# Decoder layer: attention products with the values as weights in four column tiles, softmax scaled before the product

## The chip, the cores and the metric

One Trainium2 chip, one of its cores. The metric is device time in microseconds (us). Each number of the trace is in us from the first instruction of one profiled execution.

## What is computed

One decoder layer over x of 8 batches x 256 rows x 256 channels, float32: windowed self-attention with 16 heads of 16 channels, cross-attention to 77 context rows, and a mixture of 32 experts with the best 4 per row; each of the three is added to its input and normalised. The change touches the first of them:

```python
scores = jnp.einsum('bhsd,bhtd->bhst', q, k) * SCALE
scores = scores + _window_mask(S)[None, None]      # row i sees rows i-63 .. i
weights = jax.nn.softmax(scores, axis=-1)
out = jnp.einsum('bhst,bhtd->bhsd', weights, v)
out = jnp.transpose(out, (0, 2, 1, 3)).reshape(B, S, D_MODEL)
return out @ W_out
```

## The kernel before

Five engines each run one queue, written out by hand and tied by semaphores. The queues go through rounds, one for each batch b: attention of batch b (`att`), projections of batch b+1 (`front`), the rest of attention and the cross-attention of batch b-1 (`tail`), expert choice of batch b-2 (`late`). Rounds 0, 1, 2 and 7 are written out, 3 to 6 are one loop; rounds 8 and 9 hold only tail and late work. After them the experts run over tiles of rows sorted by expert, and a last stage adds the four parts of each row and normalises.

Attention of a batch is 8 groups, g = 0 to 7. A group is a block of 64 queries (qb = g // 2) and half of the heads (r = g % 2): four pairs of heads. The two heads of a pair lie one above the other in the 128 partitions, 64 queries each. Block 0 sees 64 keys, the others 128. Per group:

1. TensorE `score` (two groups at once): bfloat16 mask into the bank (L635), then the score matmuls (L644), with the contraction over 64 rows in two row tiles.
2. VectorE `soft_max` (L1152): the negated maximum of each pair's row.
3. ScalarE `exps` (L947): four exponentials from the bank into `pb`.
4. TensorE `turn_probs` (L654): four transposes of `pb` into `bank_t`; ScalarE `probs_copy` (L955) brings them to `pt`.
5. TensorE `attend` (L669): four matmuls with `pt` (128 columns) as weights and 33 moving columns, the values of both heads of the pair and a column of ones. Each float32 matmul shows as two passes in the trace.
6. VectorE `normalise`: a reciprocal of the column of sums (L1161) and two products (L1168) from `bank_o` into `att`.

When the 8 groups of a batch are done, `tail_at` (L696) transposes `att` by four, ScalarE evicts it to `att_t` (L959), and `tail_op` (L621) multiplies by W_out. VectorE then adds the residual (L1205) and makes the first LayerNorm.

Order of TensorE's queue in a round, by groups and jobs: score 2 and 3, turn 0, xt, attend 7 of b-1, turn 1, q, attend 0, **at**, score 4 and 5, turn 2, attend 1, **op**, x2t, turn 3, attend 2, lg, score 6 and 7, turn 4, attend 3, x1t, turn 5, k, attend 4, cs, turn 6, attend 5, score 0 and 1 of b+1, rk, p2t, turn 7, v, attend 6, co. (xt, q, k, v: projections of b+1; op, x1t, cs, p2t, co: tail; x2t, lg, rk: late.)

GpSimd sets up constants and then only issues indirect DMAs: in `scatter` (L525), 8 for each batch, rows to their experts' places, as soon as VectorE has made the batch's slots (L1314). VectorE's `best_experts` of one batch waits until the scatters of the batches before it have landed.

## Time and profile before

| | us |
|---|---|
| median of 3 runs | 503.25 (501.29 to 503.67) |
| profiled execution, its own time | 503.18 |
| its span, first to last instruction | 501.4 |
| busy: TensorE matmul / weight load | 393.5 / 330.6 |
| busy: VectorE / ScalarE / GpSimd | 315.8 / 215.5 / 164.5 |

Time runs from launch to end, the span only from the first to the last instruction of the profile. The rounds fill the span to about 320 us, the experts to about 470, the last stage the rest. PE is TensorE's matmuls, PEld its weight loads, DVE VectorE, ACT ScalarE, POOL GpSimd, SP the queue that issues most DMAs. A matmul's recorded length holds its latency too; how far apart matmuls start is the better measure of what one costs.

### The profile page before, as it was taken

The numbers are of one execution on the slowest core, as the hardware profiler recorded it, in microseconds if no ns is written. First come the engines' busy times: TensorE is split into PE (matmuls) and PEld (weight loads), VectorE is DVE, ScalarE is ACT, GpSimd is POOL, SyncE is SP. The second block draws the span as 40 slices with busy tenths as digits, with TensorE's granted clock in tenths as the row PEclk, the third lists the DMA queues.
The fourth block names the chain that finished last, engine by engine and source line by source line (L and its number), as shares of the span: only waits on it lengthen the run. The fifth ranks groups of instructions, "written<-read, shape, count | busy, mean of one in ns | idle before, by whom it ended". The sixth has DMA issues, their size and how long they took to land.

```text
span 501.4 us, 10097 instructions
## 1 busy us (share of the span) xinstructions
PE 393.5 (78%) x2811; PEld 330.6 (66%) x2833; DVE 315.8 (63%) x938; ACT 215.5 (43%) x660; POOL 164.5 (33%) x190
## 2 busy tenths in 40 slices
PE   5799799999999999999999864039989989883000
PEld 4567686788888888888878753039878768772000
DVE  3334344469768687776867654617868767773296
ACT  1242254356654656546546221116555545450026
POOL 6000000000411405023060416416777777777000
PEclk9899799999999999999989565559999999998555
DMA  6302213212625344153535102154665566640794
GB/s 166 102 31 69 80 34 86 83 34 63 191 65 149 108 114 155 48 152 95 134 110 148 53 33 74 64 150 127 203 187 181 171 187 191 184 137 0 282 407 149
DMA packets 60933, 62.65 MB, mean 125 GB/s; under 512 B 16521, under 2 KB 54758, under 8 KB 60907
## 3 DMA queue, kind: packets, MB, share of 16 engines
q1 hardware_dynamic: 53227, 45.46, 31.4%
q0 software_dynamic: 7680, 16.87, 9.4%
q8 instruction: 13, 0.21, 0.2%
q14 instruction: 13, 0.11, 0.1%
HBM read 35.94 MB, written 27.36 MB: 126 GB/s over the span
## 4 chain that ended last, share of the span: by engine, by line
PE 50%; DVE 20%; DMA 10%; issue 10%; POOL 4%; ACT 2%; SPq 2%; POOLq 1%; DVEq 0%; ACTq 0%
PE bank_o L669 9%; PE bank_m L621 6%; PE bank_s L644 6%; PE bank_t L654 4%; PE bank_m L612 4%; PE bank_m L922 3%; POOL parts L536 3%; PE bank_s L902 3%; DMA parts<-qx,xs 2%; PE bank_m L913 2%; DVE mx L1152 2%; PE bank_m L735 2%; PE bank_s L635 2%; DVE att L1168 2%; PE bank_t L913 2%
## 5 line engine op out<-in xcount | busy, mean ns | idle before, releaser
L525 POOL DMA_INDIRECT rows<-xs,slot x56 | 54.1, 966 | 248.5 <-issue 134.1
L947 ACT ACTIVATE pb<-bank_s,mx 128x128 f32<-128x128 f32 (+1 forms) x256 | 69.8, 363 | 36.4 <-DVE mx L1152 30.2
L669 PEld LDWEIGHTS bank_o<-vw,pt 128*128 128x128 f32 (+1 forms) x512 | 66.1, 198 | 18.1 <-issue 15.8
L669 PE MATMUL bank_o<-vw,pt 128*128 128x33 f32 (+1 forms) x512 | 68.0, 278 | 9.9 <-DVE att L1168 7.5
L955 ACT ACTIVATE pt<-bank_t 128x512 f32<-128x512 f32 (+1 forms) x64 | 38.3, 598 | 65.2 <-PE bank_t L654 65.1
L1152 DVE TENSOR_REDUCE mx<-bank_s 128x4 f32<-128x512 f32 (+1 forms) x64 | 39.5, 618 | 25.4 <-PE bank_s L644 24.3
L536 POOL DMA_INDIRECT parts<-qx,xs x48 | 47.4, 987 | 14.6 <-issue 12.5
L644 PEld LDWEIGHTS bank_s<-kt,qx 64*128 64x128 f32 x512 | 33.7, 199 | 13.8 <-issue 12.8
L654 PE MATMUL bank_t<-ident,pb 128*128 128x128 f32 (+1 forms) x256 | 41.0, 284 | 0.3 <-ACT pt L955 0.3
L644 PE MATMUL bank_s<-kt,qx 64*128 64x128 f32 (+1 forms) x512 | 39.7, 296 | 0.8 <-DMA qx<-qt 0.8
L1068 ACT ACTIVATE xt<-keys_sb 128x256 f32 x48 | 19.6, 408 | 44.5 <-PE bank_t L913 32.8
L612 PE MATMUL bank_m<-xt,wqkv_sb 128*128 128x256 f32 x128 | 32.3, 397 | 1.6 <-ACT qt L977 0.8
L1068 ACT ACTIVATE qt<-keys_sb 128x256 f32 x48 | 19.6, 409 | 30.0 <-PE bank_m L913 28.7
L1168 DVE TENSOR_TENSOR att<-bank_o,rs 64x64 f32<-64x64 f32 x128 | 28.5, 222 | 5.9 <-PE bank_m L696 1.4
L654 PEld LDWEIGHTS bank_t<-ident,pb 128*128 128x128 f32 (+1 forms) x256 | 28.8, 140 | 4.7 <-issue 1.2
L536 POOL DMA_INDIRECT parts<-qx,xg x24 | 23.7, 988 | 19.8 <-DVE qx L1483 13.4
L612 PEld LDWEIGHTS bank_m<-xt,wqkv_sb 128*128 128x128 f32 x128 | 24.2, 199 | 5.6 <-issue 2.6
L1483 DVE SCALAR_TENSOR_TENSOR qx<-bank_m,xs 128x256 f32<-128x256 f32 x48 | 21.0, 480 | 10.2 <-PE bank_m L922 9.6
L1466 DVE COPY x1t<-bank_s 128x512 f32<-128x512 f32 x24 | 16.5, 688 | 16.3 <-PE bank_s L902 16.2
L913 PE MATMUL bank_t<-x1t,xt 128*128 128x128 f32 x192 | 26.2, 281 | 0.0
L536 POOL DMA_INDIRECT parts<-qx,wqkv_sb x24 | 23.7, 986 | 7.3 <-issue 6.4
L1161 DVE RECIPROCAL rs<-bank_o 128x4 f32<-128x4 f32 x64 | 11.3, 177 | 22.7 <-PE bank_o L669 22.7
(207 smaller groups left out, 774.2 us busy)
## 6 DMA issues: line engine op xcount, KB each, us to landing
xs<-rows SPq DMA_DIRECT2D x48, 129.0 KB, 2.3
rows<-pad_rows SPq DMA_DIRECT2D x8, 516.0 KB, 6.9
keys_sb<-in_L_ffn_keys SPq DMA_DIRECT2D x16, 256.0 KB, 3.3
values_sb<-in_L_ffn_values SPq DMA_DIRECT2D x8, 512.0 KB, 5.8
keys_sb<-parts SPq DMA_DIRECT2D x8, 512.0 KB, 7.1
values_sb<-parts SPq DMA_DIRECT2D x8, 512.0 KB, 12.8
xg<-rows SPq DMA_DIRECT2D x24, 129.0 KB
wqkv_sb<-rows SPq DMA_DIRECT2D x24, 129.0 KB
```

Source lines behind the costliest of these rows:

```text
L525: pool.indirect_dma_start(rows_dram, bass.IndirectOffsetOnAxis(ap=slot_of(b)[:, n:n + 1], axis=0), xs_of(b)[:, t, k, :], None).then_inc(sc ...
L536: pool.indirect_dma_start(parts_dram, bass.IndirectOffsetOnAxis(ap=xg[k][:, j, D:D + 1].bitcast(U32), axis=0), yb[k % RING][:, j, :], None ...
L612: last = pe.matmul(job_bank[job][:, c * S:c * S + S], weights(k, c), src[:, k, :], start=(k == 0), stop=(k == DC - 1))
L644: last = pe.matmul(banks[r][:, at:at + kw], qx[f, c * NQ + qb, 2 * a:2 * a + 2, :].rearrange("p h q -> p (h q)"), kt[f, c, k0:k0 + kw], st ...
L654: last = pe.transpose(bank_t[0:kw, a * P:a * P + P], pb[BANK_AT[g]][:, a * kw:a * kw + kw], ident[:])
L669: last = pe.matmul(bank_o[:, a * VC:a * VC + VC], pt[g % 2][0:kw, a * P:a * P + P], vw[0:kw, window, a // 2 * GP + 2 * r + a % 2, :], star ...
L913: last = pe.matmul(bank_h[u][:, j * P:j * P + P], expert_keys[u][:].rearrange("p j (c f) -> p j c f", c=DC)[:, j, c, :], xgt[u][:, j, c, : ...
L947: ins = act.activation(pb[u][:, f], bank_s[u][:, f], ACT.Exp, bias=mx[u][:, a:a + 1])
L955: act.activation(pt[g % 2][0:kw, :], bank_t[0:kw, :], ACT.Copy).then_inc(pt_done, 1)
L1068: act.activation(expert_keys[k % 2][:, j, :], keys_sb[:, bass.ds(e, 1), :, :].rearrange("p a c f -> p (a c f)"), ACT.Copy)
L1152: dve.tensor_reduce(mx[u][:], bank_s[u][:, 0:GP * kw].rearrange("p (a j) -> p a j", a=GP), AX.X, ALU.max, negate=True).then_inc(mx_done, 1)
L1168: dve.tensor_tensor(out=a4[q], in0=o3[q, :, h * DH:h * DH + DH].rearrange("p (c a) d -> p c a d", c=DC), in1=rs[g % 2][q].rearrange("p (c ...
```

## The change

- ScalarE's exponentials also put out the sum of each row (`accum_out`). VectorE's `invert` takes the reciprocal of the four sums, and GpSimd's new `scale` multiplies `pb` by it in place; `turn_probs` waits for that product in place of the exponentials.
- `attend` has the values as weights: for each of the four pairs and each of the two heads one matmul with 32 weight columns (16 of the head's values, 16 zeros) and 64 moving columns of `pt`, into partitions 32a to 32a+31 of `bank_o`; the two heads of a pair are accumulated. That is 8 matmuls in place of 4. The result lies with channels on partitions, as `tail_op` reads it.
- VectorE's `gather` copies two groups at a time from `bank_o` to `att_t`. `normalise`, `tail_at`, the eviction of `at` and `att` are gone. Columns of ones in `vw` are gone; `vw` is cleared by a longer memset and filled by two copies.
- `gather` of block 0 waits for `op` of the batch before, since it writes `att_t`, which `op` reads. `attend` waits for `gather` only at even groups.
- GpSimd's scatters are issued a round later, between the scales; those of the last three batches after all scales.
- TensorE's order: attend 2 ahead of turn 3, turn 5 behind k, turn 7 behind v, `at` gone.
- W_out is loaded in 2 DMAs in place of 8.

VectorE's order in a round is now: invert 1, cross residual (late, with its statistics), soft_max 2, gather 3 of b-1, keep_v, invert 2, soft_max 3, second LayerNorm, invert 3, soft_max 4, gather 0, invert 4, residual of op, soft_max 5, first LayerNorm, invert 5, best_gates, soft_max 6, gather 1, invert 6, soft_max 7, best_experts, keep_k, invert 7, cross_max, copies, soft_max 0 of b+1, gather 2, soft_max 1 of b+1, invert 0 of b+1, rows. Where an `invert` stands now a `normalise` or nothing stood; the rest of the order is as before.

```diff
-    VC = 2 * DH + 1
+    VC = 2 * DH
...
-        vw = sb("vw", [P, 3, PAIRS, VC])
+        vw = sb("vw", [P, 3, PAIRS, 2, VC])
...
-        rs = [sb(f"rs{i}", [P, GP]) for i in range(2)]
-        att = sb("att", [P, NQ, P])
+        rsum = [sb(f"rsum{i}", [P, GP]) for i in range(SG)]
+        rs = [sb(f"rs{i}", [P, GP]) for i in range(SG)]
...
-                w_heads = w_out.rearrange("(a r d) n -> a d r n", r=2, d=DH)
-                for a in range(PAIRS):
-                    sp.dma_start(wo_sb[DH * a:DH * a + DH], w_heads[a]).then_inc(weights_in, 16)
+                w_heads = w_out.rearrange("(c r i) n -> c i r n", c=DC, r=2)
+                for c in range(DC):
+                    sp.dma_start(wo_sb[HK * c:HK * c + HK], w_heads[c]).then_inc(weights_in, 16)
...
-            link(pool.memset(vw[:, :, :, 2 * DH:VC], 1.0))
+            link(pool.memset(vw[:], 0.0))
...
+            def scale(b, g):
+
+                kw = keys_of(g // 2)[1]
+                n = b * NG + g
+                u = BANK_AT[g]
+                pool.wait_ge(rs_done, n + 1)
+                p3 = pb[u][:, 0:GP * kw].rearrange("p (a j) -> p a j", a=GP)
+                pool.tensor_tensor(out=p3, in0=p3, in1=rs[u][:].unsqueeze(2).broadcast_to([P, GP, kw]), op=ALU.mult)\
+                    .then_inc(scaled, 1)
+
+            def scatter(b, first, last):
+
+                if first == 0:
+                    w(pool, slots_done, b + 1)
+                    w(pool, xs_done, b * TB + TB)
+                for n in range(first, last):
+                    t, k = n // TOPK, n % TOPK
+                    pool.indirect_dma_start(rows_dram, bass.IndirectOffsetOnAxis(ap=slot_of(b)[:, n:n + 1], axis=0),
+                                            xs_of(b)[:, t, k, :], None).then_inc(scattered, 16)
+
+            def round_(b, front, late):
+
+                scale(b, 1)
+                if late:
+                    scatter(b - 3, 0, 2)
+                scale(b, 2)
+                if late:
+                    scatter(b - 3, 2, 3)
+                scale(b, 3)
+                if late:
+                    scatter(b - 3, 3, 5)
+                scale(b, 4)
+                if late:
+                    scatter(b - 3, 5, 6)
+                scale(b, 5)
+                if late:
+                    scatter(b - 3, 6, 8)
+                scale(b, 6)
+                scale(b, 7)
+                if front:
+                    scale(b + 1, 0)
+
+            scale(0, 0)
+            for b in range(3):
+                round_(b, True, False)
+            with pool.Fori(3, B - 1) as b:
+                round_(b, True, True)
+            round_(B - 1, False, True)
+            for b in range(B - 3, B):
+                scatter(b, 0, TB * TOPK)
...
             def turn_probs(b, g):
                 kw = keys_of(g // 2)[1]
                 n = b * NG + g
-                pe.wait_ge(exp_done, n + 1)
+                pe.wait_ge(scaled, n + 1)
                 w(pe, pt_done, n)
...
                 window = [0, 0, 2, 1][qb]
-                pe.wait_ge(pt_done, n + 1)
-                w(pe, norm_done, 2 * n)
                 if g == 0:
                     pe.wait_ge(freed["v"], b + 1)
+                if r == 0:
+                    w(pe, att_done, b * NQ + qb)
+                w(pe, pt_done, n + 1)
                 if g == 4:
                     pe.wait_ge(vw_in, b * 32 + 32)
-                for a in range(GP):
-                    last = pe.matmul(bank_o[:, a * VC:a * VC + VC], pt[g % 2][0:kw, a * P:a * P + P],
-                                     vw[0:kw, window, a // 2 * GP + 2 * r + a % 2, :], start=True, stop=True)
+                for h in range(2):
+                    for a in range(GP):
+                        last = pe.matmul(bank_o[a * VC:a * VC + VC, r * WIN:r * WIN + WIN],
+                                         vw[0:kw, window, a // 2 * GP + 2 * r + a % 2, h, :],
+                                         pt[g % 2][0:kw, a * P + h * WIN:a * P + h * WIN + WIN],
+                                         start=(h == 0), stop=(h == 1), skip_group_check=True)
                 last.then_inc(pv_done, 1)
...
-            def tail_at(t1):
-
-                bank_free(pe, "at", t1 + 1)
-                pe.wait_ge(norm_done, t1 * (2 * NG) + 2 * NG)
-                for qb in range(NQ):
-                    last = pe.transpose(job_bank["at"][:, qb * P:qb * P + P], att[:, qb, :], ident[:])
-                last.then_inc(done["at"], 1)
-
             def tail_op(t1):
 
-                pe.wait_ge(freed["at"], t1 + 1)
+                pe.wait_ge(att_done, t1 * NQ + NQ)
...
                 if att:
                     attend(b, 0)
-                if tail:
-                    tail_at(t1)
 
                 if att:
                     score(b, 2)
...
                     late_x2t(t2)
 
                 if att:
+                    attend(b, 2)
                     turn_probs(b, 3)
-                if att:
-                    attend(b, 2)
...
-                    ins = act.activation(pb[u][:, f], bank_s[u][:, f], ACT.Exp, bias=mx[u][:, a:a + 1])
+                    ins = act.activation(pb[u][:, f], bank_s[u][:, f], ACT.Exp, bias=mx[u][:, a:a + 1],
+                                         accum_out=rsum[u][:, a:a + 1])
...
-                if tail:
-                    evict("at", t1, att_t[:].rearrange("p r (n i) -> p n r i", n=NQ),
-                          job_bank["at"][:].rearrange("p (n r i) -> p n r i", n=NQ, r=2))
 
...
-            def normalise(b, g):
-
-                qb, r = g // 2, g % 2
+            def invert(b, g):
+
                 n = b * NG + g
-                o3 = bank_o[:, 0:GP * VC].rearrange("p (a v) -> p a v", a=GP)
-                dve.wait_ge(pv_done, n + 1)
-                dve.reciprocal(rs[g % 2][:], o3[:, :, 2 * DH]).then_inc(rs_done, 1)
-                if g == 0:
-                    w(dve, done["at"], b)
-                dve.wait_ge(rs_done, n + 1)
-                a4 = heads_of(att[:, qb, :].rearrange("p (a d) -> p a d", d=DH), r)
-                for h in range(2):
-                    q = slice(WIN * h, WIN * h + WIN)
-                    dve.tensor_tensor(out=a4[q], in0=o3[q, :, h * DH:h * DH + DH].rearrange("p (c a) d -> p c a d", c=DC),
-                                      in1=rs[g % 2][q].rearrange("p (c a) -> p c a", c=DC).unsqueeze(3)
-                                      .broadcast_to([WIN, DC, 2, DH]), op=ALU.mult)\
-                        .then_inc(norm_done, 1)
+                dve.wait_ge(exp_done, n + 1)
+                dve.reciprocal(rs[BANK_AT[g]][:], rsum[BANK_AT[g]][:]).then_inc(rs_done, 1)
+
+            def gather(b, qb):
+
+                dve.wait_ge(pv_done, b * NG + 2 * qb + 2)
+                if qb == 0:
+                    w(dve, done["op"], b)
+                dve.tensor_copy(att_t[:, :, qb * WIN:qb * WIN + WIN],
+                                bank_o[:, 0:2 * WIN].rearrange("p (r q) -> p r q", r=2)).then_inc(att_done, 1)
...
-                dve.tensor_copy(vw[:, 0:TB, :, 0:2 * DH],
-                                job_bank["v"][:].rearrange("p (t a v) -> p t a v", t=TB, a=PAIRS)).then_inc(freed["v"], 1)
+                v3 = job_bank["v"][:].rearrange("p (n h d) -> p n h d", h=2, d=DH)
+                to = vw[:, 0:TB].rearrange("p t a h v -> p (t a) (h v)")
+                for h in range(2):
+                    ins = dve.tensor_copy(to[:, :, h * (VC + DH):h * (VC + DH) + DH], v3[:, :, h, :])
+                ins.then_inc(freed["v"], 1)
```

## Rows read from the trace of the kernel before

**Rows 1.** Busy time of each engine in two stretches of round 5 (start:end, us; clock; DMA)
```profile
217.89:234.46 16.57, 16.46 (x127) 14.07 (x130) 11.16 (x39) 9.37 (x30) 7.69 (x8) 1.00 0.37 127
234.46:248.54 14.08, 13.24 (x122) 11.84 (x122) 11.87 (x41) 7.86 (x25) 0.00 (x0) 1.00 0.39 86
```

**Rows 2.** The page's part 4: chain that ended last, by engine
```profile
PE 50%; DVE 20%; DMA 10%; issue 10%; POOL 4%; ACT 2%; SPq 2%; POOLq 1%; DVEq 0%; ACTq 0%
```

**Rows 3.** The chain in order of time, round 5: start, length, what, how many passes
```profile
215.58 1.05 PE bank_o L669 x8
...
216.85 1.04 PE bank_s L644 x16
...
218.01 0.03 PE bank_m L760
...
218.38 0.44 PE bank_t L654 x4
218.82 1.73 PE bank_m L621 x8
220.55 0.81 PE bank_o L669 x8
...
227.81 1.01 PE bank_o L669 x8
228.81 0.59 PE bank_m L696 x4
...
229.83 1.09 PE bank_s L644 x16
230.93 0.59 PE bank_t L654 x4
...
232.52 1.94 PE bank_m L621 x8
```

**Rows 4.** VectorE's instructions in order of time, same stretch
```profile
237.07 0.16 DVE L1193 SCALAR_TENSOR_TENSOR lnv<-mv,lnv 128x2 f32<-128x2 f32 x1
...
238.46 0.18 DVE L1161 RECIPROCAL rs<-bank_o 128x4 f32<-128x4 f32 x1
238.66 0.47 DVE L1168 TENSOR_TENSOR att<-bank_o,rs 64x64 f32<-64x64 f32 x2
...
246.57 1.30 DVE L1258 COPY xs<-x 128x1024 f32<-128x1024 f32 x2
```

**Rows 5.** ScalarE's instructions in order of time, same stretch
```profile
241.37 1.14 ACT L947 ACTIVATE pb<-bank_s,mx 128x128 f32<-128x128 f32 x4 [1.50 <-PE bank_t L654]
242.39 0.61 ACT L959 ACTIVATE x1t<-bank_m 128x512 f32<-128x512 f32 x1
...
246.67 0.33 ACT L1031 ACTIVATE p<-bank_m,cneg 128x77 f32<-128x77 f32 x1 [2.14 <-DVE cneg L1224]
246.89 0.19 ACT L1031 ACTIVATION_READ_ACCUMULATOR p<-bank_m,cneg 128x1 f32 x1
246.99 0.32 ACT L1031 ACTIVATE p<-bank_m,cneg 128x77 f32<-128x77 f32 x1
```

**Rows 6.** GpSimd's instructions in order of time, setup and a scatter
```profile
3.40 0.63 POOL L492 TENSOR_SCALAR_AFFINE_SELECT mask<-mask 64x512 bf16<-64x512 bf16 x1
...
253.69 0.96 POOL L525 DMA_INDIRECT rows<-xs,slot  x1 [0.30 <-issue]
```

**Rows 7.** Busy time in two stretches of round 7 (columns as in Rows 1)
```profile
256.00:258.00 2.00, 0.95 (x10) 0.72 (x8) 1.87 (x6) 1.65 (x7) 1.47 (x2) 1.00 0.33 118
258.00:260.00 2.00, 2.00 (x11) 1.38 (x10) 1.63 (x8) 1.50 (x5) 1.46 (x2) 0.60 0.52 152
```

**Rows 8.** The chain in order of time: batch 7's `at`, and the last scatter
```profile
285.88 1.10 PE bank_m L696 x4
...
287.01 0.61 ACT att_t L959
287.61 0.14 issue
...
327.48 2.46 DMA rows<-qx,slot_last
```

More of the change, by code:

```diff
@@ L195, in decoder_layer @@
         rs_done = sem("rs_done")
-        norm_done = sem("norm_done")
+        scaled = sem("scaled")
+        att_done = sem("att_done")
         var_done = [sem("var1_done"), sem("var2_done")]
@@ L1335, in round_ @@
                 first, second = [isinstance(b, int) and b == i for i in range(2)]
-                if tail:
-                    normalise(t1, 6)
+                if att:
+                    invert(b, 1)
                 if late:
@@ L1344, in round_ @@
                 if tail:
-                    normalise(t1, 7)
+                    gather(t1, 3)
                 if att:
                     keep_v(b)
+                    invert(b, 2)
                     soft_max(b, 3)
@@ L1352, in round_ @@
                 if att:
-                    normalise(b, 0)
+                    invert(b, 3)
                     soft_max(b, 4)
@@ L1359, in round_ @@
                 if att:
-                    normalise(b, 1)
+                    gather(b, 0)
+                    invert(b, 4)
                 if tail:
@@ L1373, in round_ @@
                 if att:
-                    normalise(b, 2)
+                    invert(b, 5)
                 if late:
@@ L1385, in round_ @@
                 if att:
-                    normalise(b, 3)
+                    gather(b, 1)
+                    invert(b, 6)
                     soft_max(b, 7)
@@ L1399, in round_ @@
                 if att:
-                    normalise(b, 4)
+                    invert(b, 7)
                 if tail:
@@ L1410, in round_ @@
                 if att:
-                    normalise(b, 5)
+                    gather(b, 2)
                 if front:
                     soft_max(b + 1, 1)
+                    invert(b + 1, 0)
                 if late:
@@ L1420, in _ @@
             soft_max(0, 1)
+            invert(0, 0)
             dve.wait_ge(consts, 1)
```

29 lines of the change are left out of this document (7 added, 22 removed).

## The prediction

> **What bounds the kernel now.** I read the busy time by stage first. In a round TensorE is nearly always busy: 16.46 of 16.57 us in its first leg and 13.24 of 14.08 in its second, at full clock [rows 1]. The legs are cut where the chain has fixed points: leg 1 runs from the rk matmuls behind score 0 and 1 to the end of op, leg 2 from there to the next rk. Together they are the round, 30.65 us. The page's chain says the same: TensorE holds half of it and VectorE a fifth [rows 2]. In order of time the chain is TensorE alone through leg 1 and, after op, almost all VectorE down to keep_k, with TensorE again from attend 5 on. So leg 1 is worth what TensorE gets or loses, leg 2 what VectorE and the engines it waits for get or lose.
>
> **Cost of the new products.** An attend of 128 keys, 8 passes, now holds TensorE for 0.81 us, 0.10 a pass; one of 64 keys takes 1.01, and the op or the transposes right behind it 0.15 to 0.2 longer (0.59 against 0.44, 1.94 against 1.73) [rows 3]. Those of 64 keys work on half of the array's rows, so I read the extra as the price of a change of array shape, 0.2 going in and 0.15 coming out, 0.35 for an excursion. After the change every attend is one: 32 weight columns between full-array work.
>
> The stream inside is not in the trace. Each group has 16 passes of 64 moving columns. A full pass of 256 columns costs 1.73/8 = 0.216 us, so one of 64 costs 0.054. The nearest rows are the scores, the only float32 passes in tiles: 16 passes of 128 columns, which one by one would be 1.73, take 1.09 with their entry, so 0.055 a pass and two tiles do run at once [rows 3]. By that pattern (two passes of a matmul in turn, beside those of the next tile) the new group streams in 8 x 0.054 = 0.43; with the excursion 0.78. Bounds: 16 passes at the 0.025 to 0.03 of the small rk matmuls and no excursion, 0.45. Above, the score of 64 keys: half the moving columns, yet still 1.04, since its weights have 128 columns; with a way out, 1.2. I take 0.78, because the new weights have a quarter of those columns.
>
> The Trainium skill, TensorEngine Tiling (Array Packing), Key Properties, says that changing the tiling mode drains the engine, and that different tiles load and multiply in parallel. The 0.15 to 0.2 of [rows 3] agree with the first and the score's 0.055 a pass with the second; by a rule of four tiles at once a group would stream in 0.21, not 0.43, which is inside my lower bound.
>
> **Leg 1.** It holds attends 6, 7, 0 and 1: now 0.81 + 0.81 + 1.01 + 1.00 = 3.63. Gone with them are the four `at` transposes, 0.59, a gap of 0.05, and op's 0.21 behind a 64-key attend. Added: 4 x 0.78 = 3.12. Sum -1.36 us.
>
> Can the new chain keep up? Counted from the leg's start: VectorE has just made copies and reduces group 0's maximum by 1.2; exps 0 to 2.55; the copy of p2t to 2.95, pt 7 to 3.5, exps 1 to 4.7; invert 1 to 5.0; cross residual with its statistics, 2.25, to 7.25; maximum 2 to 7.9; exps 2 to 9.5; invert 9.8; scale 11.15; turn 2 could start at 11.3. TensorE gets there at 12.0. Slack 0.7. This rests on two new costs. Exponentials with sums: four take 1.02 us now (241.37 to 242.39), and the one accumulator read that the trace has starts the next activation 0.10 later, so 1.45 for a group of 128 keys, 0.4 more [rows 5]. Scale: GpSimd has no product of two operands here. Below it lies a select over 512 bfloat16 elements in one stream, 0.63 us [rows 6]; above, three such streams one after the other (two in, one out), 1.9. I take two, 1.25. Add 0.14 for each hand-over [rows 8].
>
> **Leg 2.** Removed from VectorE's chain: three normalises at 238.46 to 239.13, 0.67 each [rows 4], and attend 5 behind the last of them, 1.05 [rows 3], as TensorE will have done it before keep_k: -3.06. Added: gather 0, which waits for op and stands ahead of the residual, 0.30 (between one and two of the 0.23 products [rows 4]); invert 4 behind it, 0.20; invert 5 waits for exps 5: 0.14 + 1.45 + 0.14 = 1.73 after its maximum where the first LayerNorm took 1.39 (237.07 to 238.46), so 0.34, and 0.20 itself; exps 6 has no other work over it than gather 1, so its full 1.73, and invert 6, 0.20. Sum +2.97. Leg 2 changes by -0.1 us. TensorE needs 12.6 of the 14.0, so here its gain is idle time.
>
> **What is queued behind the waits.** An invert blocks VectorE until ScalarE is done; soft_max of the next group stands behind it, and behind that exps. A scale blocks GpSimd's scatters, each 0.96 + 0.30 us [rows 6]: the two behind scale 5 end about 2.5 after it and land at most 2.46 from the issue of the last [rows 8], while VectorE comes to its wait on them in best_experts some 4.5 after scale 5: just hidden. GpSimd then has 8 x 1.26 + 8 scales, about 19 us a round. Copies of 1.30 us [rows 4] now meet scale 7. I charge 0.3 a round for VectorE and GpSimd standing in each other's way; the slack of 0.7 takes part of it.
>
> The Trainium skill, SBUF — State Buffer, says that VectorE's copies in its faster mode and GpSimd lock each other out for a whole instruction. The trace of before never has them side by side, so no row shows it. The Trainium skill, GPSIMD Engine Reference, Performance versus the Vector engine, has 4.5 us for a float32 product of 2048 elements; scaled, an estimate of 1.12 for the scale, where I have 1.25, and no other result.
>
> **Other edits.** keep_v in two copies is hidden by exps 2. Fewer W_out DMAs shorten SP's queue in round 0, where the chain doesn't run through them. The longer memset ends before the first scores need the masks. In the tail batch 7 loses `at`, its copy and a hop: 1.10 + 0.61 + 0.14 = 1.85 us [rows 8], but its last group gets the read of sums, invert and scale, 0.4 + 0.3 + 1.4: nothing left. The last scatters wait for the slots of batch 7 as before.
>
> **Sum.** -1.36 - 0.1 + 0.3 = -1.2 us a round. Rounds 1 to 6 have both legs; I count rounds 0 and 7 for half a round together: 6.5 x 1.2 = 7.8 us. The profiled execution took 503.18, which is the median of 503.25 within 0.1. Forecast: 495.4, say 495.5.
>
> **Rivals.**
> Forecast (0.49): the tiles overlap by two or better and the chain holds. With a group at 0.45, leg 1 gains until its slack of 0.7 is gone: -1.9 a round, -12, 491; with 0.9 it is -0.7 a round, 499. Its own range is 484 to 500.
> Passes one by one (0.19): the column tiles don't overlap, or weights set the pace as in the 64-key score. A group is 1.2. Leg 1 then has +1.7 over my sum and TensorE's work in leg 2, 9.5 + 4 x 1.2 = 14.3, passes the chain by 0.3: +0.8 a round, +5: 508. It ends on the slower side from about 1.0 us a group on. For it: the 64-key score at 1.04. Against: its wide weights.
> GpSimd becomes the late one (0.14): a scale of 1.9, or scatters and copies that hold each other up. Scale 2 comes 0.65 later, at the end of its slack, and the last scatters land 1.5 to 2 late, at which VectorE waits in best_experts, with keep_k and score 0 behind it: +1.3 to +1.8 a round, result 501 to 507. It decides from a scale of about 1.7 us on.
> Clock (0.10): TensorE's idle 1.4 us before score 0 lies in one piece. In round 7 it was busy for only 0.95 of 2 us, and right behind that its clock was granted at 0.60 [rows 7], between its two levels of 2.4 and 1.2 GHz, and the transposes that take 0.59 elsewhere took 1.1. About 4 us went at the low level, 2 lost. Once a round that is +2 x 6.5 = 13: 508.
> No effect (0.08): TensorE's gain in leg 1 is eaten by its chain, 501 to 505.
>
> **Numbers.** Range 484 to 511. Differences under 0.5%, 2.5 us, can't be told from no change. Faster 0.57 (the forecast, and parts of the GpSimd and last case), same 0.13, slower 0.30.
>
> **What would show it.** Starts of attend's 16 passes: 0.43 us for a group if right, 0.86 or more if one by one. Behind each attend a first pass about 0.15 late. L947 with a read each, 1.45 a group. GpSimd's product at 1.2. VectorE idle before the reciprocal, released by ScalarE, longest for group 6. TensorE idle before score 0, and the clock there. A VectorE wait on DMA in best_experts, or turn 2 released by GpSimd, would show the GpSimd rival.

## The result and the profile after

The changed kernel takes 481.36 us (median of 4 runs, 481.01 to 483.55) against 503.46 before (501.29 to 507.52, with one run more than the three counted above): ratio 0.956, interval 0.949 to 0.963. It gains 22.1 us where I forecast 7.8, and lies under my range. The direction came as forecast, and in a steady round the mechanism too, in the main; the size did not, and half of the gain came in rounds to which the forecast gave almost none.

Busy time of each engine in the two legs of a steady round, cut at the same points as [rows 1]:

```profile
198.60:213.54 14.94, 14.54 (x159) 11.10 (x158) 10.38 (x33) 11.47 (x53) 7.07 (x8) 1.00 0.34 109
213.54:227.14 13.60, 11.54 (x152) 9.27 (x150) 10.69 (x37) 8.28 (x37) 8.37 (x9) 1.00 0.48 134
```

Leg 1 fell from 16.57 to 14.94, leg 2 from 14.08 to 13.60. In leg 1 TensorE is still busy nearly all of the time, in leg 2 it now stands for 2.1 us. Where the new products stand in TensorE's chain, in order of time (beside [rows 3]):

```profile
201.28 0.44 PE bank_t L689 x4
201.72 0.36 PE bank_o L706 x16
202.08 1.06 PE bank_m L766 x4
...
205.66 0.36 PE bank_o L706 x16
206.02 0.16 issue
206.18 0.60 PE bank_t L689 x4
...
211.24 0.36 PE bank_o L706 x16
211.60 1.94 PE bank_m L656 x8
```

A group's 16 passes take 0.36 us, 0.0225 each, where 8 passes took 0.81 to 1.01. In this chain nothing shows on the way into the column tiles, and the price of an excursion is booked on the way out: the four transposes take 0.60 and not 0.44, with a gap of 0.16 ahead of them, and op 1.94 as behind a 64-key attend before. The chain goes by where matmuls end. By where they start, some 0.1 of the price lies ahead of the group (the transposes in front of an attend hold TensorE from 201.12 to 201.65, 0.53 us, and not 0.44); the total is about the same.

VectorE, GpSimd and ScalarE, each in order of time (beside [rows 4 to 6]); in brackets what ended the idle time before:

```profile
197.01 0.29 DVE L1241 TENSOR_REDUCE cmx<-bank_m 128x2 f32<-128x154 f32 x1
197.33 0.91 DVE L1244 TENSOR_SCALAR cneg<-cmx 128x2 f32<-128x2 f32 x1
...
209.48 0.60 DVE L1213 SCALAR_TENSOR_TENSOR lnv<-mv,lnv 128x2 f32<-128x2 f32 x1
...
221.94 0.18 DVE L1183 RECIPROCAL rs<-rsum 128x4 f32<-128x4 f32 x1 [1.49 <-ACT pb L973]
```

```profile
197.17 1.04 POOL L523 TENSOR_TENSOR pb<-pb,rs 128x512 f32<-128x512 f32 x1 [2.46 <-DVE rs L1183]
...
209.03 1.04 POOL L523 TENSOR_TENSOR pb<-pb,rs 128x512 f32<-128x512 f32 x1 [1.58 <-DVE rs L1183]
```

```profile
209.71 0.37 ACT L973 ACTIVATE pb<-bank_s,mx 128x128 f32<-128x128 f32 x1 [0.50 <-DVE mx L1176]
209.97 0.19 ACT L973 ACTIVATION_READ_ACCUMULATOR pb<-bank_s,mx 128x1 f32 x1
210.06 0.36 ACT L973 ACTIVATE pb<-bank_s,mx 128x128 f32<-128x128 f32 x1
...
211.09 0.61 ACT L1004 ACTIVATE qt<-bank_m 128x512 f32<-128x512 f32 x1
```

The scale takes 1.04 us. A group's exponentials with sums take 1.38 (209.71 to 211.09). VectorE's small operations that coincide with a scale last until it ends: cneg ends at 198.24 and scale at 198.21; both of these VectorE operations normally take 0.16 to 0.17 ([rows 4] has the second).

The table counts from one score of group 0 to the next, as TensorE starts it:

| stretch | before | after | difference | my forecast |
|---|---|---|---|---|
| start and round 0 | 54.29 | 50.57 | -3.7 | together with round 7: -0.6 |
| round 1 | 37.77 | 30.68 | -7.1 | -1.2 |
| round 2 | 32.42 | 29.97 | -2.5 | -1.2 |
| round 3 | 30.66 | 28.93 | -1.7 | -1.2 |
| rounds 4 to 6 | 91.97 | 85.64 | -6.3 | -3.6 |
| round 7 to its rk (247.11 to 277.92; 225.79 to 255.41) | 30.81 | 29.62 | -1.2 | see round 0 |
| rest of the span | 223.5 | 223.9 | +0.4 | 0 |

Half of the gain lies in rounds 0 and 1. Busy time in rounds 1 and 2 (columns as in [rows 1]), in the kernel before, then in the changed one:

```profile
54.29:92.06 37.77, 36.88 (x246) 28.27 (x250) 16.10 (x49) 15.33 (x48) 0.00 (x0) 0.92 0.23 67
92.06:124.48 32.42, 31.99 (x249) 26.66 (x252) 21.33 (x74) 17.48 (x56) 0.00 (x0) 1.00 0.12 31
```

```profile
50.57:81.25 30.68, 30.23 (x308) 20.36 (x308) 13.29 (x39) 17.21 (x76) 8.21 (x9) 1.00 0.32 91
81.25:111.22 29.97, 28.36 (x318) 21.03 (x311) 17.74 (x62) 19.80 (x86) 6.75 (x8) 1.00 0.22 60
```

Before, TensorE was busy nearly all through both rounds, so there its time counts in leg 2 as well as in leg 1. TensorE from the end of round 0 on, in order of time, in the kernel before, then in the changed one:

```profile
49.26 0.60 PE L654 MATMUL bank_t<-ident,pb 128*128 128x128 f32 x4
53.08 1.40 PE L669 MATMUL bank_o<-vw,pt 128*128 128x33 f32 x8 [3.22 <-DVE att L1168]
54.29 0.61 PE L635 MATMUL bank_s<-mask,ident_bf 128*128 128x256 bf16 x2
54.83 1.97 PE L644 MATMUL bank_s<-kt,qx 64*128 64x64 f32 x16
56.74 1.12 PE L654 MATMUL bank_t<-ident,pb 128*128 128x128 f32 x4
57.65 3.27 PE L621 MATMUL bank_m<-wqkv_sb,xt 128*128 128x256 f32 x8
```

```profile
48.19 0.43 PE L706 MATMUL bank_o<-pt,vw 128*32 128x64 f32 x16
50.57 0.39 PE L670 MATMUL bank_s<-mask,ident_bf 128*128 128x256 bf16 x2 [1.96 <-DVE kt L1344]
50.89 1.11 PE L679 MATMUL bank_s<-kt,qx 64*128 64x64 f32 x16
51.93 1.99 PE L656 MATMUL bank_m<-wqkv_sb,xt 128*128 128x256 f32 x8
```

Before, attend 5 waited 3.2 us for normalise 4, which stood on VectorE behind add_bias, bias_scores and keep_k. Right behind that the v projection took 3.1 us (57.65 to 60.76) where it takes 1.7, the clock being granted at 0.50. After, attend 5 waits for nothing of VectorE's; only score 0 waits, 2.0 us, and in this trace the same v projection takes 1.8. Other traces with the same wait did lose clock there (see e13), so of the 7.1 us of round 1 up to 1.7 are this trace's luck.

### The profile page after: what moved, and what is told of

Read it like the earlier page. It is cut to its first block, busy times and chain, and to the rows that moved or that the text cites. A ratio compares the mean times of both kernels' runs of the same rounds, so it can differ in the third digit from the quotient of the medians.

```text
span 479.3 us, 11286 instructions
## 1 busy us (share of the span) xinstructions
PE 361.0 (75%) x3313; PEld 284.1 (59%) x3313; DVE 297.5 (62%) x850; ACT 235.2 (49%) x908; POOL 227.0 (47%) x254
## 4 chain that ended last, share of the span: by engine, by line
PE 40%; DVE 16%; issue 15%; DMA 11%; POOL 9%; ACT 5%; SPq 2%; POOLq 1%; DVEq 0%; ACTq 0%
PE bank_m L656 5%; POOL parts L571 5%; PE bank_s L679 4%; PE bank_t L689 4%; PE bank_m L647 4%; ACT pb L973 3%; POOL rows L533 3%; PE bank_m L948 3%; PE bank_o L706 2%; PE bank_s L928 2%; DMA keys_sb<-parts 2%; PE bank_s L670 2%; DMA rows<-xs,slot 2%; PE bank_m L766 2%; DMA parts<-qx,xs 2%
## 5 line engine op out<-in xcount | busy, mean ns | idle before, releaser
L523 POOL TENSOR_TENSOR pb<-pb,rs 128x512 f32<-128x512 f32 (+1 forms) x64 | 59.7, 933 | 135.7 <-DVE rs L1183 135.5
L973 ACT ACTIVATE pb<-bank_s,mx 128x128 f32<-128x128 f32 (+1 forms) x256 | 87.2, 356 | 28.1 <-DVE mx L1176 26.0
L533 POOL DMA_INDIRECT rows<-xs,slot x56 | 55.6, 994 | 26.9 <-issue 13.9
L973 ACT ACTIVATION_READ_ACCUMULATOR pb<-bank_s,mx 128x1 f32 x256 | 53.1, 207 | 0.0
L689 PE MATMUL bank_t<-ident,pb 128*128 128x128 f32 (+1 forms) x256 | 42.3, 290 | 1.6 <-issue 0.9
L1183 DVE RECIPROCAL rs<-rsum 128x4 f32<-128x4 f32 x64 | 11.1, 174 | 37.1 <-ACT pb L973 37.0
L689 PEld LDWEIGHTS bank_t<-ident,pb 128*128 128x128 f32 (+1 forms) x256 | 28.8, 140 | 8.8 <-issue 2.8
L706 PE MATMUL bank_o<-pt,vw 128*32 128x64 f32 (+1 forms) x1024 | 28.4, 230 | 3.6 <-DVE att_t L1190 2.7
L706 PEld LDWEIGHTS bank_o<-pt,vw 128*32 128x32 f32 (+1 forms) x1024 | 17.9, 111 | 17.5 <-issue 13.2
```

Of the source, the lines that this page charges most:

```text
L523: pool.tensor_tensor(out=p3, in0=p3, in1=rs[u][:].unsqueeze(2).broadcast_to([P, GP, kw]), op=ALU.mult)\
L533: pool.indirect_dma_start(rows_dram, bass.IndirectOffsetOnAxis(ap=slot_of(b)[:, n:n + 1], axis=0), xs_of(b)[:, t, k, :], None).then_inc(sc ...
L689: last = pe.transpose(bank_t[0:kw, a * P:a * P + P], pb[BANK_AT[g]][:, a * kw:a * kw + kw], ident[:])
L706: last = pe.matmul(bank_o[a * VC:a * VC + VC, r * WIN:r * WIN + WIN], vw[0:kw, window, a // 2 * GP + 2 * r + a % 2, h, :], pt[g % 2][0:kw, ...
L973: ins = act.activation(pb[u][:, f], bank_s[u][:, f], ACT.Exp, bias=mx[u][:, a:a + 1], accum_out=rsum[u][:, a:a + 1])
```

## The experiments

Each is timed beside the kernel before, whose median there is 502.7 to 504.2 us; I compare medians with that or with 481.36, and rounds by one trace each. Two things make single traces differ. The first scores start at 14.7 to 15.1 us in some and at 16.9 to 17.5 in others, so differences of 2 us in the length of round 0 alone say nothing. And in most traces TensorE's clock is granted at its lower level for a few us in one round or another; a steady round that meets this takes 1.4 to 1.9 us longer. I compare rounds at the same granted clock where I can.

**e1: the stall of round 0, in the kernel before.**

```diff
                         add_bias(i)
-                    bias_scores()
...
                 if front:
                     soft_max(b + 1, 1)
+                if first:
+                    bias_scores()
```

> The kernel before, with one thing moved: VectorE's bias_scores of round 0 stands behind normalise 5 and the maximum of group 1, no longer ahead of keep_k. Theory A (half of the change's 22 us is a stall of round 0 and the clock it cost in round 1: attend 5 waited for normalise 4, which stood behind bias_scores and keep_k): TensorE's gap of 3.2 us falls to about 1.6, the clock stays up, and the run gains 4 to 6 us, to 497.5 to 499.5. Rival B (the gain is in the products and the hand-overs of every round): only the 1.7 us of bias_scores are gained, 501.7, or nothing.

500.05 us, ratio 0.991 (0.988 to 0.995): 2.9 us gained, between the theories. TensorE:

```profile
50.71 1.05 PE L669 MATMUL bank_o<-vw,pt 128*128 128x33 f32 x8 [1.42 <-DVE att L1168]
...
53.93 3.03 PE L621 MATMUL bank_m<-wqkv_sb,xt 128*128 128x256 f32 x8
```

The wait fell from 3.2 to 1.4 us, yet the v projection still took 2.9 us. So the stall is real, and with 1.4 of it left the clock fell all the same in this execution. Five of the ten runs lie at 496.7 to 498.8 us, where theory A has them, and five at 501.3 to 504.1; this trace is one of the second five. The mean granted clock of whole runs is 0.893 in the first five and 0.886 in the second, which fits a round 1 that kept its clock in the first, but no trace shows it.

**e2: one column tile for all, in the changed kernel.**

```diff
-                        last = pe.matmul(bank_o[a * VC:a * VC + VC, r * WIN:r * WIN + WIN],
+                        last = pe.matmul(bank_o[0:VC, a * P + r * WIN:a * P + r * WIN + WIN],
```

> The changed kernel, but all 8 matmuls of a group go to column tile 0 (partitions 0 to 31 of the bank, next to one another in the columns), so that no two can run at once; the result is left wrong. Theory A (column tiles run at once and this makes a group 0.36 us long): a group now takes 16 x 0.054 = 0.86, TensorE's leg 1 gets 4 x 0.5 = 2.0 us longer, leg 2 hides it; 8 rounds give +13 to +18 us, 495 to 499. Rival B (a group is bound by loads or issue, not by tiles): a group stays at 0.36 to 0.45 and the time within 3 us of the changed kernel's.

(A transpose ahead of round 0 fills the bank first.) 500.11 us: 18.7 more than the changed kernel, ratio to before 0.994 (0.991 to 0.997). Chain in order of time:

```profile
209.31 1.01 PE bank_o L706 x16
210.32 0.59 PE bank_m L639 x4
```

A group takes 1.01 us, 0.063 a pass, against 0.36. Theory A stands, 1 us above its span: four tiles at once are worth 0.65 us a group, and a steady round is 31.25 us, longer than the 30.65 of before. Without the overlap nearly all of the gain would be gone, as my rival of passes one by one said, though that rival priced a group at 1.2 and the whole at 508.

**e3: the hand-over at each group put back, in the changed kernel.** `gather` copies one group, at each old place of normalise; gathers 0 and 1 stay together, as op stands behind attend 1.

```diff
-                if r == 0:
-                    w(pe, att_done, b * NQ + qb)
+                if g == 0:
+                    w(pe, att_done, b * NG)
+                elif g > 1:
+                    w(pe, att_done, b * NG + g)
...
-                dve.tensor_copy(att_t[:, :, qb * WIN:qb * WIN + WIN], ...
+                dve.tensor_copy(att_t[:, r, qb * WIN:qb * WIN + WIN], bank_o[:, r * WIN:r * WIN + WIN]).then_inc(att_done, 1)
```

> The changed kernel with VectorE's gather for each group where normalise of that group stood, and attend of groups 2 to 7 waiting for the gather of the group before it (two groups no longer share a wait). Theory A (the hand-over between attend and VectorE at each group was a large part of the cost before, above all in round 0, where attend 5 waits behind bias_scores and keep_k): round 0 loses about 3 us and the clock falls at its end, later rounds lose 0.5 to 1 us each: 489 to 494. Rival B (the hand-over costs nothing once the copy is 0.2 us): under 3 us, 481 to 484.

488.98 us, +7.6: theory A, at the lower end of its span. Round 1 went from 30.68 to 33.99 us, and attend 5 of round 0 waited 2.44 us. Rounds 3, 5 and 6 are 28.8 to 29.2 us, 0.2 to 0.5 longer than in the changed kernel, and round 4, in which the granted clock was 0.94, is 30.4. Busy time of two stretches around the wait:

```profile
44.00:51.00 7.00, 4.56 (x43) 3.31 (x44) 3.69 (x9) 2.59 (x10) 1.04 (x1) 1.00 0.57 151
51.00:60.00 9.00, 8.84 (x77) 6.76 (x80) 1.07 (x4) 2.96 (x17) 1.65 (x2) 0.62 0.23 78
```

The clock of 0.62 over 9 us is the loss of round 1. Half of it (1.7 us) also goes in traces with the changed kernel's own wait of 2.0 us (see e13). Sharing one wait between two groups is a real part of the change, one that my sum had only in leg 2.

**e4: a scale of almost nothing, in the changed kernel.** Only one column of each pair is multiplied.

```diff
-                pool.tensor_tensor(out=p3, in0=p3, in1=rs[u][:].unsqueeze(2).broadcast_to([P, GP, kw]), op=ALU.mult)\
+                pool.tensor_tensor(out=p3[:, :, 0:1], in0=p3[:, :, 0:1], in1=rs[u][:].unsqueeze(2), op=ALU.mult)\
```

> The changed kernel with GpSimd's product over one column of each pair only (the rest of the probabilities stay unscaled), so that it takes some 0.15 us and not 1.04. Theory A (the chain over GpSimd has slack before TensorE; what it costs is VectorE's small instructions that GpSimd locks out, as cneg at 0.91 for 0.17): 0.3 to 0.8 us a round gained, 475 to 479. Rival B (the scale is on the chain in every round): over 1 us a round, 473 or less. Rival C: no effect, 480 to 482.

478.77 us, -2.6: theory A. The intervals of the two ratios overlap (0.947 to 0.960 here), but the steady round carries it: 28.17 us where it was 28.54, both at full clock. VectorE's cneg is short again:

```profile
197.82 0.17 DVE L1244 TENSOR_SCALAR cneg<-cmx 128x2 f32<-128x2 f32 x1
```

**e5: no sums, in the changed kernel.** `accum_out` is left out and rsum filled with a constant, so the normalisation isn't computed.

```diff
-                    ins = act.activation(pb[u][:, f], bank_s[u][:, f], ACT.Exp, bias=mx[u][:, a:a + 1],
-                                         accum_out=rsum[u][:, a:a + 1])
+                    ins = act.activation(pb[u][:, f], bank_s[u][:, f], ACT.Exp, bias=mx[u][:, a:a + 1])
```

> The changed kernel without accum_out: the exponentials put out no sums, and the reciprocal is taken of a constant, so the probabilities aren't normalised rightly. Each group's exponentials fall from 1.38 to about 1.0 us. Theory A (in leg 2 the chain runs through the exponentials of groups 5 and 6, with VectorE waiting for them in front of the inverts, 0.8 of the 28.5 us of a round): 0.5 to 0.9 us a round, 474 to 478. Rival B (ScalarE has slack everywhere but at group 6): 0.35 a round, 478.5 to 479.5.

476.35 us, -5.0, a round of 27.9: theory A. The sums cost about twice what the scale does (0.64 us a round against 0.37), which fits exponentials on leg 2's chain and the scale beside it.

**e6: the product on VectorE, in the changed kernel.**

```diff
                 dve.reciprocal(rs[u][:], rsum[u][:]).then_inc(rs_done, 1)
+                dve.wait_ge(rs_done, n + 1)
...
+                dve.tensor_tensor(out=p3, in0=p3, in1=rs[u][:].unsqueeze(2).broadcast_to([P, GP, kw]), op=ALU.mult)\
+                    .then_inc(scaled, 1)
```

> The changed kernel with the product of probabilities and reciprocals on VectorE right behind each invert, and the scatters back at their old place on an otherwise idle GpSimd. Theory A (leg 2 is VectorE's chain, so each group's 0.6 to 0.7 us there is paid: 5 groups of leg 2, some of leg 1 hidden): +3 to +4.5 us a round, 505 to 515, slower than the kernel before. Rival B (the 1.04 us on GpSimd with its lock-outs costs as much as 0.65 on VectorE): under 1 us a round, 481 to 489.

508.52 us, ratio to the kernel before 1.011 (1.006 to 1.016): theory A, 1% slower than before, with all else of the change in place. Each product there is 0.69 us behind a wait for ScalarE, in order of time:

```profile
203.21 0.18 DVE L1147 RECIPROCAL rs<-rsum 128x4 f32<-128x4 f32 x1 [1.28 <-ACT pb L936]
203.42 0.69 DVE L1150 TENSOR_TENSOR pb<-pb,rs 128x512 f32<-128x512 f32 x1
204.03 0.68 DVE L1193 TENSOR_TENSOR r<-bank_m,xr 128x512 f32<-128x512 f32 x1
```

Rounds 3 to 6 are 32.2, 34.3, 34.4 and 33.8 us, with the clock granted at 0.99, 0.88, 0.92 and 0.95. By an estimate from these (the share of full speed not granted, times the round) 9 of the 20 us lost in the four are clock, and 11 are the product and the waits that it brings. GpSimd's 1.04 beside the chain is cheap; VectorE's 0.69 on it costs 27 us in all, the clock included.

**e7: TensorE's three swaps undone, in the changed kernel** (turn 3 ahead of attend 2, turn 5 of k, turn 7 of v).

```diff
                 if att:
-                    attend(b, 2)
                     turn_probs(b, 3)
+                    attend(b, 2)
```

> The changed kernel with TensorE's three swaps undone: turn 3 ahead of attend 2, turn 5 ahead of k, turn 7 ahead of v. Theory A (scale is ready before TensorE comes to the transposes even in the old order, except group 7, whose scale runs until 198.2 and stands behind exps 7): 0.3 to 1 us a round lost, 483 to 489. Rival B (the swaps were needed: turn 5 and 7 stall TensorE for over 1 us each): 492 or more. Rival C: no effect, 480 to 483.

482.36 us, +1.0, rival C; the interval of its ratio (0.958 to 0.961) lies within that of the changed kernel. In its trace turn 5 waits 0.68 us for GpSimd in every steady round, and the wait for x1t behind it falls from 1.14 to 0.56. Two steady rounds at full clock are 29.19 and 28.75 us, where the changed kernel has 28.93 and 28.54; the two between them, with the clock granted at 0.94, took 30.46. So at the same clock the old order costs 0.2 to 0.3 us a round. Whether it also costs clock more often, one trace can't show.

**e8: two swaps of VectorE, in the changed kernel.**

```diff
-                    invert(b, 6)
                     soft_max(b, 7)
+                    invert(b, 6)
...
-                    invert(b, 7)
-                if tail:
                     cross_max(t1)
+                if att:
+                    invert(b, 7)
```

> The changed kernel with two swaps in VectorE's order: the maximum of group 7 ahead of invert 6, and cross_max ahead of invert 7. Theory A (VectorE's wait of 1.5 us for exps 6 is on the chain of leg 2, and GpSimd's scale 7 locks VectorE's cneg out for 0.75): invert 6 still waits, but exps 7 follow exps 6 at once and cneg comes 0.75 us sooner: 0.5 to 1.0 us a round, 474 to 478. Rival B (invert 6 must still wait ahead of best_experts, so only cneg is gained): 0 to 0.4 a round, 478 to 482.

481.25 us: rival B, and 28.6 us a round as before. VectorE in order of time:

```profile
222.19 0.68 DVE L1176 TENSOR_REDUCE mx<-bank_s 128x4 f32<-128x512 f32 x1
223.75 0.18 DVE L1183 RECIPROCAL rs<-rsum 128x4 f32<-128x4 f32 x1 [0.89 <-ACT pb L973]
...
224.33 0.75 DVE L1305 CAST top_f<-top_i 128x8 f32<-128x8 uint32 x1
```

The wait for exps 6 is 0.6 shorter, and the next small operation, a cast that takes 0.17 elsewhere, now meets scale 6 and takes 0.75. What was gained went back there: keep_k starts 27.6 us into the round in both kernels.

**e9: keep_k right behind maximum 7, and x1t's eviction ahead of exps 6, in the changed kernel.**

```diff
                     soft_max(b, 7)
+                if front:
+                    keep_k(b + 1)
```

> The changed kernel with two moves: VectorE's keep_k stands right behind the maximum of group 7, ahead of bias_scores and best_experts, and ScalarE evicts x1t ahead of exps 6. Theory A (leg 2 is now a chain in which TensorE waits 1.1 us for x1t and 0.6 for keep_k in every round, and 2.0 for keep_k in round 0): those waits go, 1 to 1.5 us a round and 1.5 in round 0: 469 to 475. Rival B (what stands behind keep_k now, exps 6 or p2t and rk, takes its place): under 0.4 us a round, 478 to 481.

484.17 us (481.34 to 486.73): rival B in kind, though above its 481. Both waits are gone, and another is there, of p2t for exponentials that stand behind cross_max and so behind best_experts:

```profile
204.62 0.41 PE L758 MATMUL bank_m<-ident,p 128*77 128x128 f32 x2 [1.47 <-ACT p L1056]
```

This trace is of the longest of four runs; two of them took 481.3 and 481.8, as the changed kernel. Three of its steady rounds took 29.9 to 30.2 us, with the clock granted at 0.94 and the low stretch right behind this wait; the fourth kept the clock and took 28.30, 0.24 less than in the changed kernel. So the moves are worth a little at full clock, and what made this run longer is the clock lost in those three rounds.

**e10: half of the products, in the kernel before.** Two of four pairs; half of the heads are left out.

```diff
-                for a in range(GP):
+                for a in range(2):
                     last = pe.matmul(bank_o[:, a * VC:a * VC + VC], ...
```

> The kernel before, with attend's matmuls for two of the four pairs only (half of the heads left out): a group takes 0.4 us in place of 0.81 to 1.0, close to the 0.36 of the changed kernel, and nothing else changes. Theory A (about 1.6 us a round come from the cheaper product in leg 1, the rest of the 22 us from the hand-over and the transposes that are gone): 488 to 492. Rival B (the cheaper product is nearly all of it): 484 or less. Rival C (VectorE's chain with normalise holds the rounds): 496 or more.

487.91 us, ratio 0.969 (0.963 to 0.975), -15.3 against the kernel before, timed beside it: theory A. A group takes 0.36 to 0.60 us, a steady round 28.8, which is 1.8 less (TensorE waits for normalise again, up to 0.8). Round 1 is 34.1 us, 3.7 less than before, with the same wait of 3.2 us ahead of it and the same granted clock of 0.92: there both legs gain. (Two small matmuls ahead of round 0 fill the bank first, here and in e15.)

**e11: normalise 4 ahead of keep_k, on top of e1.**

```diff
-                if front:
-                    keep_k(b + 1)
                 if att:
                     normalise(b, 4)
+                if front:
+                    keep_k(b + 1)
```

> The kernel before with bias_scores late (as in e1) and also normalise 4 ahead of keep_k in every round, so that attend 5 no longer waits behind keep_k. Theory A (TensorE's wait in round 0 falls under a microsecond or two, so the clock stays up in round 1; 0.6 us of idle time goes in each later round, but keep_k comes 0.7 later): 3 to 6 us under e1, 494 to 497. Rival B (the clock falls in round 1 as before and the later rounds stay as they are): 499 to 501.

494.53 us, ratio 0.981, -8.7. TensorE in rounds 0 and 1:

```profile
54.66 1.05 PE L669 MATMUL bank_o<-vw,pt 128*128 128x33 f32 x8 [0.83 <-DVE att L1168]
...
57.39 1.89 PE L621 MATMUL bank_m<-wqkv_sb,xt 128*128 128x256 f32 x8
```

The clock stays up (the v projection takes 1.7), round 1 is 34.5 us, 3.3 less than before, and rounds 3 to 6 are 29.8 each, 0.8 less: theory A. Two moves in the order of the kernel before were worth 8.7 us.

**e12: the passes of a pair in turn, in the changed kernel** (loops over heads and pairs swapped).

```diff
-                for h in range(2):
-                    for a in range(GP):
+                for a in range(GP):
+                    for h in range(2):
```

> The changed kernel with the two heads of a pair in turn (loops over pairs and heads swapped): four passes in a row go to one column tile, no longer two. Theory A (tiles overlap only where passes of different tiles stand next to each other, as my sum had it): a group goes from 0.36 to about 0.6 to 0.7, +0.9 to 1.4 us a round in leg 1, 488 to 493. Rival B (passes are queued per tile, so order is free): no effect, 480 to 483.

482.65 us, no effect, and in the chain

```profile
208.43 0.38 PE bank_o L706 x16
```

Rival B: with four passes in a row on one tile a group takes 0.38, not 0.36. The pattern on which I built 8 x 0.054 = 0.43 (a matmul's two passes in turn, overlapped only with the next tile's) isn't how the tiles work.

**e13: a longer wait in round 0 alone, in the changed kernel.**

```diff
                     bias_scores()
+                    dve.memset(filler[:], 0.0)
```

> The changed kernel with a memset of 2048 columns (about 1.7 us) on VectorE in round 0 only, behind bias_scores and ahead of keep_k, so that TensorE waits some 3.7 us there and not 2.0, longer than the 3.2 of the kernel before. Theory A (a longer wait in round 0 costs round 1 its clock, as in the kernel before, so the change's gain in rounds 0 and 1 is stall and clock together): +1.7 us of wait and about +3 in round 1, 485 to 487. Rival B (the clock of round 1 doesn't hang on this wait): +1.7, 482.5 to 483.5.

484.32 us (482.69 to 489.68), +3.0: between A and B, with runs on both sides. Its trace is of the longest of the four:

```profile
57.67 0.39 PE L671 MATMUL bank_s<-mask,ident_bf 128*128 128x256 bf16 x2 [4.04 <-DVE kt L1345]
57.99 1.42 PE L680 MATMUL bank_s<-kt,qx 64*128 64x64 f32 x16
59.34 3.32 PE L657 MATMUL bank_m<-wqkv_sb,xt 128*128 128x256 f32 x8
```

The clock fell and round 1 took 32.32 against 30.68. (It had been low from 35 to 45 us too, ahead of the memset.) But the longer wait isn't shown to be the reason. e8, whose wait there is the changed kernel's, has

```profile
50.98 0.39 PE L670 MATMUL bank_s<-mask,ident_bf 128*128 128x256 bf16 x2 [1.95 <-DVE kt L1344]
51.30 1.33 PE L679 MATMUL bank_s<-kt,qx 64*128 64x64 f32 x16
52.57 3.40 PE L656 MATMUL bank_m<-wqkv_sb,xt 128*128 128x256 f32 x8
```

and a round 1 of 32.32 too. The table has the same place in all traces. What the clock took there is an estimate: the share of full speed not granted, summed from 4 us ahead of round 1's first score to 8 us behind it.

| trace | TensorE's last wait in round 0 | lost to the clock | round 1 |
|---|---|---|---|
| before; e10 | 3.2 | 3.4 | 37.8; 34.1 |
| e3 | 2.4 | 3.4 | 34.0 |
| e13 | 4.0 | 1.7 | 32.3 |
| e4, e5, e6, e7, e8, e12 | 1.9 to 2.0 | 1.7 | 31.8 to 32.5 |
| e1 | 1.4 | 1.7 | 36.5 |
| the changed kernel | 2.0 | 0 | 30.7 |
| e2; e11; e15 | 1.3; 0.8; 0.8 | 0 | 35.7; 34.5; 31.2 |
| e9; e14 | none | 0 | 30.7; 30.7 |

So six of seven traces with the changed kernel's wait lost 1.7 us to the clock, and the one that didn't is the changed kernel's own. The stall before went with 3.4. So the change likely saves clock there, by these traces mostly 1.7 us and not the 3.4 of the two traces shown above. Of the longer wait this experiment shows only that in one trace 2 us more of it cost no more clock.

**e14: leg 2 rearranged, in the changed kernel:** e9, and cross_max right behind keep_k, and rk behind v on TensorE.

```diff
                 if front:
                     keep_k(b + 1)
+                if tail:
+                    cross_max(t1)
...
+                if late:
+                    late_rk(t2)
                 if att:
                     turn_probs(b, 7)
```

> The changed kernel with leg 2 rearranged: VectorE's keep_k and cross_max right behind the maximum of group 7 and ahead of best_experts, ScalarE's eviction of x1t ahead of exps 6, and TensorE's rk behind v. Theory A (the waits of e9 came from p2t, whose exponentials stood behind best_experts through cross_max): TensorE no longer waits over 0.5 us anywhere, 0.8 to 1.5 us a round less, 470 to 476. Rival B (exps 6, now later, and scale 7 hold turn 6 and turn 7): no gain, 480 to 485.

478.75 us, ratio to before 0.950 (0.946 to 0.954), -2.6 against the changed kernel: between the theories, and the fastest complete kernel here. The two intervals overlap a little, so it is likely, not certain, that it beats the changed one. Its co still waits 1.1 us for p2t's eviction.

**e15: e10 and e11 together, in the kernel before** (half of the heads left out).

> The kernel before with half of attend's matmuls (e10, half of the heads left out) and with normalise 4 and bias_scores moved (e11). Theory A (the change's 22 us are the cheaper product and the hand-over of attend 5, which add up): e10 gained 15 and e11 9, of which some is the same clock in round 1, so 480 to 484, as the changed kernel. Rival B (they are largely the same time): 485 to 488.

477.90 us, ratio 0.949, -26.3 against the 504.24 of the kernel before, where e10 and e11 gave -15.3 and -8.7. That is 2.3 more than the two together and under theory A's span, so product and hand-over are different time. No run takes out the four `at` transposes alone; [rows 3] have 0.64 us a round for them and the gap behind.

## Why the prediction was wrong, step by step

- **What bounds the kernel:** right for rounds 3 to 6, where leg 1 moved with TensorE and leg 2 with VectorE's chain. In rounds 1 and 2 TensorE bounds both legs.
- **Cost of the new products:** too high. I had 0.43 in the stream and 0.35 for the excursion, 0.78. Measured are 0.36, and behind the four attends of leg 1 (co 1.06 for 0.94; 0.32 with the gap ahead of turn 1; 0.16 ahead of score 4; op's 0.21) 0.2 on average: 0.56 to 0.6. The Trainium skill, TensorEngine Tiling (Array Packing), Key Properties, says that different tiles load and multiply in parallel. The trace agrees (0.36 against the 1.01 of e2), but my estimate from it, 0.21 for four at once, is too low, as my 0.43 for two at a time is too high.
- **Leg 1:** forecast -1.36, measured -1.63. The cheaper groups gave 0.7 more, and 0.46 came back at its start, where p2t waited for exponentials held up by cneg, locked out by scale 7.
- **The chain keeps up:** right. Turn 2 never waited for GpSimd. I had 1.25 and 1.45 for scale and exponentials; they took 1.04 and 1.38. My estimate of 1.12 by the Trainium skill, GPSIMD Engine Reference, Performance versus the Vector engine, was closer; the 4.5 us there are of an add, not of a product as I wrote.
- **Leg 2:** forecast -0.1, measured -0.48. The terms held in kind: the wait for exps 6 was there (1.49), gather 0 took 0.29, and a gather waited for op (1.60).
- **Standing in each other's way:** right in size, 0.3 charged, e4 gives 0.37 a round with the scale itself. The Trainium skill, SBUF — State Buffer, Who interferes with whom, says that whichever of VectorE and GpSimd starts first on their shared ports keeps them for its whole instruction. The traces agree: cneg 0.91, lnv 0.60 and in e8 a cast of 0.75, each ending with the scale that it met.
- **Sum:** this step failed. I wrote "I count rounds 0 and 7 for half a round together" and gave rounds 1 and 2 a steady round's gain. Rounds 0 and 1 gave 10.8 where I had at most 1.8, round 2 2.5 where I had 1.2. Steady rounds gave 2.0 (rounds 3 to 6: 8.1 in four) where I had 1.2: 3.3 us of the miss of 14.3. The size of the group alone isn't the reason: with the cheapest that I allowed, 0.45, my sum had 491. Two things were missing.
  - In rounds 1 and 2 TensorE was busy for 36.88 of 37.77 us and 31.99 of 32.42, so the four groups that I put down as idle time in leg 2 count there. e10, with cheaper products alone, shows it: 3.7 us less in round 1 at the same clock, where a steady round has 1.8 less.
  - The chain of waits showed attend 5 of round 0 released by VectorE after 3.2 us, and a clock of 0.50 from 55 to 60; the changed kernel's attend of odd groups waits for no gather. I had removed this wait in leg 2, as "attend 5 behind the last of them, 1.05", but not asked where the same edit meets a longer wait. e3 puts a wait of 2.4 us back and loses 3.3 us in round 1; e11 takes the wait down to 0.8 in the kernel before and gains 3.3 there. Up to half of this clock is chance of the changed kernel's trace (e13).

  Of the 22 us the cheaper product is the larger part: e10 gives 15, e11 for the hand-over 9, and e15 that they add up. With some 5 for the `at` transposes (0.64 in 8 rounds), less 5.0 for the sums (e5) and 2.6 for the scale (e4), that makes some 21, an estimate that takes the parts as independent.
- **Tail:** right; +0.4, in a stretch that differs by several us from trace to trace.
- **Rivals:** passes one by one is refuted (e2 has its price), the GpSimd one too (e4, e7). The clock rival looked for clock lost once a round in the new wait ahead of score 0. In rounds 1 to 6 of the changed kernel the wait is 0.6 us where there is one and the granted clock was 1.00. Only the wait of round 0, 2.0 us, went with lost clock, in the traces of six variants, 1.7 us once; the old wait of 3.2 had gone with 3.4.

## What to carry to other kernels

Walk the written-out first rounds by themselves: an edit that removes a wait of 0.6 us in the steady round may remove one of 3 us, and a slow clock behind it, in round 0. In the first rounds, ask anew which engine is busy all through: work that is idle time in the steady round counts there. Where an engine is the bound, weigh cheap order changes first: two moves alone gave the kernel before 8.7 us, where the whole change gave 22. Extra work belongs beside the chain even where it is slower there: the same product cost 2.6 us in all on GpSimd at 1.04 each, and 27 more on VectorE at 0.69, clock included. A single trace may have had luck with the clock: look at the same stretch in all traces before you name a cause.

## What the runs showed of the hardware

- Float32 passes of 32 weight columns by 64 moving columns start 0.0225 us apart over four column tiles and 0.063 apart in one (e2); the order over the tiles doesn't matter (e12: 0.38 for 16).
- A float32 product of 128 x 512 on GpSimd takes 1.04 us, of 128 x 256 0.61; on VectorE 0.69 for the first (e6).
- VectorE operations on 2 to 8 columns in SBUF, not only its large copies, wait for a running GpSimd product to end: 0.91, 0.60 and 0.75 where they take 0.17.
- An accumulator read behind each of four exponentials lengthens a group from 1.02 to 1.38 us.
- A TensorE wait of 2.0 us at the end of round 0 was followed by matmuls at the lower clock in six traces (e4 to e8, e12) and not in the changed kernel's; waits of 1.4 (e1), 2.4 (e3), 3.2 (before, e10) and 4.0 (e13) were, waits of 0.8 (e11, e15) and 1.3 (e2) were not. In rounds 3, 4 and 6 of e9 a wait of 1.5 was, in round 5 it was not. The length of a single wait doesn't tell.
